# Turned rows and router product issued ahead of the scores in batches 2 and 3 of a tile

### What is the reference?

```python
x = x + cross_attention(layernorm(x), ctx)      # 64 batches, 32 rows each, 257 context rows, 16 heads
x = x + local_attention(layernorm(x))           # band of 5 keys, softmax, one head of 256
x = x + expert_ffn(layernorm(x))                # router picks one of 8 experts for each row

q, k, v = x_n @ Wq, context @ Wk, context @ Wv
attn = softmax(q @ k.T * scale) @ v             # in each of 16 heads
out = attn @ Wo
Q, K, V = y_n @ lWq + bq, y_n @ lWk + bk, y_n @ lWv + bv   # y_n: the normalised rows of the second step
router_logits = z_n @ Wr + br                   # z_n: the normalised rows of the third step
```

### Which lines change?

In batch 2 the transposes of `xn2` (`middle(T, 2)`) stand ahead of the scores and no longer behind them. In batch 3 the same holds for the router product (`router_logits(T)`). No instruction is added or taken away, and the order on the other engines stays as it was.

```diff
                     has_q, has_out, has_local = parts(T)
+                    if k == 2:
+                        middle(T, k)
+                    if k == 3 and has_local:
+                        router_logits(T)
                     if in_tiles(T):
                         scores(n, k)
                     if k == 0 and has_q and not (isinstance(T, int) and T == 0):
                         turn_next_rows(T)
                     if k == 1:
                         end(T, k)
-                    if k == 2:
-                        middle(T, k)
-                    if k == 3 and has_local:
-                        router_logits(T)
```

### What does the profiler show before the change?

One profiled execution on the slowest core, in us unless ns is written; L12 is line 12 of the kernel. 1 busy time (PEld: TensorE's weight loads), 2 busy tenths in 40 slices (PEclk: granted clock), 3 DMA queues, 4 the chain that ended last, 5 costly groups with the idle time before them and its releaser, 6 DMA issues.

```text
span 752.9 us, 26418 instructions
## 1 busy us (share of the span) xinstructions
PE 711.8 (95%) x9203; PEld 604.7 (80%) x9204; DVE 469.1 (62%) x1378; ACT 452.7 (60%) x1071; POOL 425.5 (57%) x564
## 2 busy tenths in 40 slices
PE   8999999999999999999999849998999999997994
PEld 7788888888888888888888737887888788886874
DVE  4466677667766776777767589959625861196000
ACT  4657666666666666666666154756566565654762
POOL 6466656565556555555653114766666667574643
PEclk9999999999999999999999969999999999999997
DMA  7222232333232433243325603274127412360000
GB/s 224 82 74 80 78 92 77 91 70 98 77 91 64 103 77 91 63 103 78 85 73 179 251 14 113 78 248 148 43 79 232 160 36 89 129 213 17 21 7 0
DMA packets 55439, 73.92 MB, mean 98 GB/s; under 512 B 6269, under 2 KB 41118, under 8 KB 55392
## 3 DMA queue, kind: packets, MB, share of 16 engines
q1 hardware_dynamic: 49248, 60.36, 27.5%
q0 software_dynamic: 2944, 8.13, 3.6%
q10 hardware_dynamic: 3200, 4.80, 1.7%
HBM read 66.90 MB, written 7.27 MB: 99 GB/s over the span
## 4 chain that ended last, share of the span: by engine, by line
PE 81%; DVE 10%; DMA 3%; ACT 2%; issue 2%; SPq 0%; POOLq 0%; POOL 0%; ACTq 0%; DVEq 0%
PE ps_s L1684 14%; PE ps_kv L1324 11%; PE ps_kv L1316 10%; PE ps_p L1363 7%; PE ps_s L1335 5%; PE ps_o L1349 5%; DVE w L1298 4%; PE ps_o L1704 3%; DVE w L1295 3%; PE ps_p L1636 3%; PE ps_kv L1636 3%; DMA w_raw<-in_L_ffn_W_dram 3%; PE ps_m L1458 2%; PE ps_m L1415 2%; PE ps_m L1394 2%
## 5 line engine op out<-in xcount | busy, mean ns | idle before, releaser
L766 ACT ACTIVATE prob<-prob,neg_max 128x257 f32<-128x257 f32 x256 | 111.2, 500 | 46.0 <-DVE neg_max L966 44.4
L966 DVE CUSTOM_DVE_ANT_0 prob<-ps_s,mask_add 128x257 f32<-128x257 f32 x256 | 94.8, 422 | 65.1 <-PE ps_s L1335 65.1
L1295 DVE CAST w<-w_raw 128x512 fp32r<-128x512 f32 x94 | 70.2, 747 | 75.8 <-DMA w_raw<-in_L_ffn_W_dram 75.8
L1684 PE MATMUL ps_s<-w,h_hi 128*128 x368 | 93.5, 406 | 12.3 <-DVE w L1298 5.3
L603 POOL TENSOR_TENSOR ctx_parts<-ctx_raw,ctx_parts 128x512 fp32r<-128x512 f32 x64 | 82.7, 1293 | 31.2 <-ACT ctx_parts L761 30.3
L1298 DVE TENSOR_TENSOR w<-w_raw,w 128x512 fp32r<-128x512 f32 x112 | 98.0, 878 | 3.7
L1684 PEld LDWEIGHTS ps_s<-w,h_hi 128*128 128x128 f32 x368 | 68.3, 190 | 31.9 <-issue 17.3
L1316 PE MATMUL ps_kv<-ctx_parts,wkv_hi 128*128 128x256 f32 x512 | 85.9, 295 | 0.2 <-POOL ctx_parts L603 0.2
L1324 PE MATMUL ps_kv<-wkv_hi,ctx_parts 128*128 128x256 f32 x512 | 84.9, 293 | 1.0 <-ACT kT L770 0.7
L1363 PE MATMUL ps_p<-ident,prob 128*128 128x128 f32 x512 | 77.4, 273 | 0.9 <-DVE probT L988 0.8
L706 POOL TENSOR_TENSOR h_lo<-h,h_hi 128x512 fp32r<-128x512 f32 x46 | 64.9, 1412 | 23.4 <-ACT h_hi L884 23.3
(11 more groups left out here) (247 smaller groups left out, 1538.0 us busy)
## 6 DMA issues: line engine op xcount, KB each, us to landing
w_raw<-in_L_ffn_W_dram SPq DMA_DIRECT2D x24, 1024.0 KB, 7.8
ctx_raw<-in_ctx_turned_dram SPq DMA_DIRECT2D x63, 256.0 KB, 3.6
mask_add<-mask_dram SPq DMA_DIRECT2D x64, 128.5 KB, 3.4
rows_dram<-x3n ACTq DMA_DIRECT2D x16, 256.0 KB, 4.3
w_raw<-in_L_ffn_W_dram SPq DMA_DIRECT2D x8, 512.0 KB, 5.6
xt<-in_x_dram SPq DMA_DIRECT2D x16, 128.0 KB, 2.1
xr<-in_x_dram SPq DMA_DIRECT2D x16, 128.0 KB, 2.3
slot_x<-rows_dram,slot_ids POOLq DMA_INDIRECT x23, 3.7
```

What stands on the lines that cost most here:

```text
L766: a.activation(prob[:, g, :], prob[:, g, :], ACT.Exp, bias=neg_max[:, g:g + 1], scale=-1.0).then_inc(exp_done, 1)
L966: d.tensor_tensor_reduce(prob[:, r, :], ps_s[r][:, 0:J], mask_add[:, k, :], -(HD ** -0.5), 3.0e38, ALU.add, ALU.min, neg_max[:, r:r + 1]). ...
L1295: d.tensor_copy(w[:, b, HI, part], raw[:, b, part]).then_inc(rounded, 1)
L1684: last = t.matmul(ps_z2[:, :], h1_parts[hp][:, f, :], weight(w23, e % BUFFERS23, wp, f * F2, F2), start=(hp == HI and wp == HI and f == 0) ...
```

### How long did it take before?

| | before |
|---|---|
| time, median of 3 (range) | 751.25 us (750.15 to 752.66) |
| the profiled execution's own time | 755.89 us |
| its span | 752.9 us |
| PE busy | 711.8 us (95%) |
| PEld busy | 604.7 us (80%) |
| DVE busy | 469.1 us (62%) |
| ACT busy | 452.7 us (60%) |
| POOL busy | 425.5 us (57%) |
| PE's share of the chain that ended last | 81% |

### What happened to the run time?

Change in run time: +0.71%.

| | before | with the change |
|---|---|---|
| time, median (range, runs) | 751.08 us (750.15 to 752.66, 6) | 757.12 us (754.45 to 758.61, 6) |
| ratio, 95% interval | | 1.0071 [1.0048, 1.0095] |
| the profiled execution's own time | 755.89 us | 754.45 us |
| its span | 752.9 us | 752.7 us |

The change costs 6.0 us by the medians, and 3.6 to 7.1 us by the interval. The two profiled executions don't show this in their spans, as they are two single executions, and what comes behind the last of the transposes of batch 2 took 345.4 us in the one before and 342.7 us in the one after (340.8 to 347.1 us over the eight traces of this case). The tiles' stage is steady, and there the traces can be laid side by side.

A forecast was written before the change was run, and what follows sets the result against it. TensorE was taken to bound the kernel where the change acts; 751.25 us plus 4.1 for the xn2 wait in 14 tiles plus 0.3 for tight ps_m turns gave about 755.7 us, range 751.5 to 759.0.

The forecast's parts named there:

- TensorE is the bound in the tiles, so a wait put before it is paid in full: Tiles: TensorE busy all 25.00 us, VectorE 17.90; the change removes no TensorE work, only brings or removes idle time.
- xn2 is not ready when the transposes come: Batch 2: moved transposes would like to start at 230.39, but VectorE finishes xn2 at 230.63; the wait returns every tile.
- The size, 0.29 us a tile: Batch 2: transposes start near 230.68 instead of 230.39, everything behind 0.29 us later; 14 tiles give 4.1 us.
- Batch 3 doesn't wait, and costs about nothing: Batch 3: router's rows copied by 236.44, slot opens at 236.61, so no wait; idle VectorE and ScalarE absorb later scores.
- The allowance of 0.3 us for tight turns of the PSUM bank: Scores 0.6 us later in batch 3: 0.3 us allowed in all for turns of ps_m that become tight.
- The way to the other side: Rival: one small-to-full change fewer per batch, xn2's wait hidden by TensorE's queue; saves 4.5 us, about 746.8; chance faster 0.11.
- The forecast's price, 0.15 us for each change from the scores' small tiles to full ones: TensorE, both batches: 0.15 us lost per change from small to full tiles; 2 x 15 x 0.15 = 4.5 us.

### Why was the prediction right, and which term was small?

The kernel went from 751.08 to 757.12 us, against 755.7 us forecast. The main cause is that TensorE now stands still in batch 2 of a tile until VectorE has finished the normalised rows xn2. With the same order of work, but the transposes reading rows that had long been finished, the kernel took 749.73 us; with the wait in place it takes 757.12. The path and the wait were forecast as they came. That the sum came so near is in part luck, as the wait cost more than forecast, and a saving that the sum left out took some of it back.

**TensorE is the bound in the tiles, so a wait put before it is paid in full.** Right. It was busy for all of 25.00 us of a tile before, and for 24.67 us after. A tile grew from 25.21 to 25.54 us. The trace puts that growth at this place: from the probabilities' transposes to the keys' products, batch 2 went from 2.21 to 2.59 us, 0.38 us more. In the run with the router product moved alone, batch 3 went from 5.36 to 5.32 us (from the probabilities' transposes ahead of its scores to the values' product, line 1324, behind the local scores). Net that is 0.34 us, and the tile grew by 0.32.

**xn2 is not ready when the transposes come.** Right. In the trace after the change xn2 ends at 231.35 us and the transposes start at 231.50, and the wait comes back in each tile: 12 times in 300 us, 3.8 us in all. That the chain up to xn2 moves along with TensorE's delay, so that it isn't paid once but each time, shows in that regularity.

**The size, 0.29 us a tile.** This is the term that was mis-sized. The forecast took the slot of the scores, 230.39, for the start that the transposes would have had, and 0.05 us from the end of xn2 to TensorE's start, read behind the last tile. Two numbers differ. In the tiles the start came 231.50 - 231.35 = 0.15 us after the end. And without the wait the transposes would have started earlier than the scores had: 0.43 us after the probabilities' transposes before them (229.33 - 228.90), where the scores had 0.52 us. With the wait it was 231.50 - 230.57 = 0.93 us, so the wait as a whole is 0.50 us a tile, more than the 0.33 us that the trace shows as idle. The order by itself gives a part back. From the probabilities' transposes to the keys' products, batch 2 took 2.21 us before, 2.06 us in the new order with nothing to wait for (230.96 - 228.90), and 2.59 us with the wait. So the order gave 0.15 us and the wait took 0.53 us over this stretch. Net it is 0.38 us a tile, 5.3 us in 14 tiles, where 4.1 us were forecast.

**Batch 3 doesn't wait, and costs about nothing.** Right. With the router product alone moved the kernel took 749.88 us, ratio 0.9987 [0.9968, 1.0006]. In the chain of waits the router product fell from 0.54 to 0.43 us. The product for the local scores rose from 0.44 to 0.56 us, as it now waits until VectorE has taken the logits out of the PSUM bank: its weight load starts 0.06 us after that, where before the bank was free 0.36 us early. The allowance of 0.3 us for tight turns of the PSUM bank was too small on its own (0.12 us a tile is 1.7 us), but the saving that stands against it wasn't in the sum either (0.11 us a tile, 1.5 us). In the whole tile they cancel, and a little more: 352.3 against 353.0 us for 14 tiles.

**The way to the other side: fewer changes between small and full tiles of TensorE, with the wait hidden.** One half of it is real. With the wait out of the way a tile took 25.02 us, against 25.23 us in the old order on the same data: 0.21 us a tile, 2.9 us in 14 tiles, and 1.7 us between the two medians. Forecast for it were 4.5 us. The other half, that TensorE's queue would hide the wait, did not happen. The forecast's price, 0.15 us for each change from the scores' small tiles to full ones, is what batch 2 gave (2.21 to 2.06 us). Batch 3, from the probabilities' transposes to the local values' product, gave 0.11 us (2.36 to 2.25 us), and the local scores' product took some of it back.

The Trainium skill, in "TensorEngine Tiling (Array Packing)", section Key Properties, says that changing the tiling mode, not just the tile, drains TensorE. The trace agrees in so far as the weight load stands idle where the shape of the tiles changes. These are its loads in batch 3, before the change and after it (in brackets the idle time before each):

```profile
236.61 0.23 PEld L1335 LDWEIGHTS ps_s<-kT,qd 32*64 32x64 f32 x16 [0.17 <-issue]
237.23 0.52 PEld L1423 LDWEIGHTS ps_m<-wr,turned 128*128 128x128 f32 x4 [0.39 <-issue]
```

```profile
238.12 0.23 PEld L1335 LDWEIGHTS ps_s<-kT,qd 32*64 32x64 f32 x16
238.74 0.64 PEld L1349 LDWEIGHTS ps_o<-v,probT 128*32 128x32 f32 x64 [0.39 <-issue]
```

The 0.39 us behind the scores has not gone, it now stands ahead of the product that weighs the values (line 1349). What went is 0.17 us, here and in batch 2.

**Whether it is the wait or the later scores.** Moving only the turned rows gave 756.28 us, the whole cost. Moving only the router product, with its scores later too, gave 749.88 us. Moving both with nothing to wait for gave 749.73 us, with the scores behind the moved pieces in both batches. In batch 2 they then came 0.22 us later than before; with the wait they came 0.75 us later, and no run has them that late without the wait. In batch 3 the later scores cost the 0.12 us at the local scores' product, about what the router product saved. So the later scores have a small price, and the order more than pays it.

**Left open.** The tiles' stage grew by 4.5 us from the first of these transposes to the last, and the median by 6.0 us. The interval, 3.6 to 7.1 us, holds both, so nothing is claimed of the difference. Nor was it tried why TensorE starts 0.15 us after xn2 in the tiles and 0.05 us behind the last tile. That the one is in the loop and the other not doesn't explain it by itself, as the load of the local scores' product, in the loop too, starts 0.06 us after the VectorE operation that it waits for.

### What carries over to other kernels?

Before a piece is moved ahead on the engine that bounds a loop, look up in the trace when its input is finished, and compare that with the new slot, not the old one. Free time of 0.4 us in front of a wait is eaten by a move of 0.6 us, and in a loop the wait is paid in each round when the producer hangs on the same engine. Don't take the delay between two engines from one place for another: at this wait it was three times that behind the last tile (0.15 and 0.05 us).

A gain of the order and a wait that it opens can sit in the same move: here, over a whole tile, the order was worth 0.21 us and the wait cost 0.52 us (25.23, 25.02 and 25.54 us a tile). The half that had no wait could be moved alone at no cost. The other half would break even, by an estimate from 2.59 and 2.21 us, with xn2 ready about 0.4 us sooner; no run tried that, as the one that moved xn2 forward got it only 0.1 us sooner.

### What did the runs show of the hardware?

The same VectorE operation, a tensor_scalar of 128x256 float32 from SBUF to SBUF, took 0.38 us when GpSimd's tensor_tensor of 128x512 (1.28 us) ended 0.13 us after its start, and 0.95 us when it ran wholly beside that operation. In the kernel before, with only xn2's normalising put ahead of the moments of x3n on VectorE, the line's summary reads (ns, least/median/most):

```profile
L957 DVE TENSOR_SCALAR xn<-x,moments,rstd x16: 381/946/1090, 52.7 to 426.6; 128x256 f32<-128x256 f32 x16
```

and in the kernel before as it was

```profile
L957 DVE TENSOR_SCALAR xn<-x,moments,rstd x16: 380/382/428, 52.5 to 426.0; 128x256 f32<-128x256 f32 x16
```

So in the kernel with the change, starting it 0.7 us sooner made it finish only 0.1 us sooner (0.33 to 0.22 us of wait). VectorE's statistics of 128x256 (line 950) beside the same GpSimd operation kept their 0.42 us. The Trainium skill, in "VectorE: DVE Perf Modes", section Two Vector instructions with no wait between them, calls the second SBUF read interface of VectorE, which a one-input operation in a two-port mode reads through, shared with GpSimd. These times are in keeping with that; no run here measured which of the two waits for which.
